# A graph-attention edge stage: the scatters follow the gathers by seven steps in place of twelve, and the copy of the input rows is issued within five steps

## The edit

`LAG` goes from 12 to 7. The scatters of step q are issued behind the gathers of step q + 7, and `agg` has 10 buffers in place of 15. The ten parts of the copy are issued two at a time in the first five steps of ScalarE's program, in place of one in each of the first ten.

```diff
-    LAG = 12
+    LAG = 7
     LA = LAG + 3
...
                 for n in range(EG + 3):
                     if n < EG:
                         turn(n)
-                    if n < 10:
-                        copy_rows(n)
+                    if n < 5:
+                        copy_rows(2 * n)
+                        copy_rows(2 * n + 1)
                     if 0 <= n - 2 < EG:
                         sums(n - 2)
```

## The program it belongs to

```python
def _L0_gnn_ref(x, edge_src, edge_dst, W, a_src, a_dst):
    h = jnp.einsum('nf,hfo->nho', x, W)
    e_s = jnp.einsum('nho,ho->nh', h, a_src)
    e_d = jnp.einsum('nho,ho->nh', h, a_dst)
    scores = jax.nn.leaky_relu(e_s[edge_src] + e_d[edge_dst], NEG_SLOPE)
    m = jax.ops.segment_max(scores, edge_dst, num_segments=N)
    ...
    alpha = ex / jnp.maximum(denom[edge_dst], 1e-09)
    msg = alpha[:, :, None] * h[edge_src]
    agg = jax.ops.segment_sum(msg, edge_dst, num_segments=N)
    return jax.nn.relu(agg).reshape(N, H * F_OUT)
...
x = x + _L0_gnn_ref(_layernorm(x, axis=-1), src, dst, L0_gnn_W, L0_gnn_a_src, L0_gnn_a_dst)
x = x + _L0_ffn_ref(_layernorm(x, axis=-1)[None], ...)[0]
```

## Where the time went without the edit

| | |
|---|---|
| time, median of 3 | 3119.75 us (3116.93 to 3120.78) |
| profiled execution | 3124.07 us, span 3122.3 us |
| PE, DVE, ACT, POOL busy | 85%, 69%, 60%, 53% of the span |
| tenth part of the copy issued; last landed | 159.8 us; about 172 us |
| edge stage's last scatter starts | 352.6 us |
| indirect DMAs of the stage on GpSimd | 158 gathers and 77 scatters in the trace |

### Its profile

How to read it: one execution, slowest core, us unless ns; L and a number is a source line. 1 busy time by engine, 2 the same in 40 slices (tenths; PEclk the granted TensorE clock), 3 DMA queues, 4 the chain that set the end, 5 groups by cost and what they waited for, 6 DMA issues and landing times. The chain is left out here.

```text
span 3122.3 us, 54788 instructions
## 1 busy us (share of the span) xinstructions
PE 2652.1 (85%) x18588; PEld 2377.4 (76%) x18588; DVE 2156.2 (69%) x6209; ACT 1881.2 (60%) x4198; POOL 1647.1 (53%) x1578
## 2 busy tenths in 40 slices
PE   6688499149999999999997788859989746999997
PEld 5566244049999999999997566637779636999997
DVE  5588478447777777777775677738967675555564
ACT  4566378336666667676764677739968634444443
POOL 7577457767777777777773555321101104456552
PEclk9878599679999999999998899979999868999999
DMA  8876687642322332432331333216746501111110
GB/s 264 294 233 218 202 224 227 234 167 59 97 66 70 122 127 76 137 124 75 128 129 40 121 102 108 83 64 218 242 164 243 187 23 31 34 45 47 47 39 31
DMA packets 160039, 401.34 MB, mean 129 GB/s; under 512 B 65286, under 2 KB 69526, under 8 KB 156880
## 3 DMA queue, kind: packets, MB, share of 16 engines
q0 software_dynamic: 94240, 193.73, 19.3%
q1 hardware_dynamic: 64896, 182.92, 18.1%
q10 hardware_dynamic: 624, 21.19, 1.8%
HBM read 596.38 MB, written 161.70 MB: 243 GB/s over the span
## 5 line engine op out<-in xcount | busy, mean ns | idle before, releaser
L1381 PE MATMUL bank<-moe_x_high,moe_w 128*128 128x256 f32 x2752 | 501.9, 284 | 4.5 <-issue 2.6
L1381 PEld LDWEIGHTS bank<-moe_x_high,moe_w 128*128 128x128 f32 x2752 | 431.6, 193 | 5.1 <-issue 2.8
L1393 PE MATMUL bank<-moe_w,moe_h_high 128*128 128x256 f32 x1376 | 396.3, 288 | 0.0
L1381 PE MATMUL bank<-moe_x_low,moe_w 128*128 128x256 f32 x1376 | 390.6, 284 | 0.0
L1395 PE MATMUL bank<-moe_w,moe_h_low 128*128 128x256 f32 x1376 | 389.4, 283 | 0.0
L1394 PE MATMUL bank<-moe_w,moe_h_high 128*128 128x256 f32 x1376 | 389.2, 283 | 0.0
L1267 ACT ACTIVATE moe_h_raw<-bank,moe_biases 128x256 f32<-128x256 f32 x688 | 358.6, 521 | 29.8 <-PE bank L1381 29.8
L1268 ACT ACTIVATE moe_h_high<-bank,moe_biases 128x256 fp32r<-128x256 f32 x688 | 362.4, 527 | 0.0
L1353 DVE TENSOR_TENSOR moe_h_low<-moe_h_raw,moe_h_high 128x256 fp32r<-128x256 f32 x688 | 278.6, 425 | 17.7 <-ACT moe_h_high L1268 6.1
L1381 PEld LDWEIGHTS bank<-moe_x_low,moe_w 128*128 128x128 f32 x1376 | 265.6, 193 | 0.0
L1394 PEld LDWEIGHTS bank<-moe_w,moe_h_high 128*128 128x128 f32 x1376 | 264.2, 192 | 0.0
(11 more groups left out here) (413 smaller groups left out, 8011.2 us busy)
## 6 DMA issues: line engine op xcount, KB each, us to landing
rt_rows<-scratch_X SPq DMA_DIRECT2D x40, 512.0 KB, 6.4
scratch_D<-moe_zeros SPq DMA_DIRECT2D x40, 512.0 KB
ns_rows<-scratch_X SPq DMA_DIRECT2D x40, 512.0 KB, 3.4
ns_dd<-scratch_D POOLq DMA_DIRECT2D x40, 512.0 KB, 4.9
nu_rows<-scratch_X SPq DMA_DIRECT2D x40, 512.0 KB, 3.5
out<-nu_base POOLq DMA_DIRECT2D x40, 512.0 KB
ge_whole<-in_moe_w SPq DMA_DIRECT2D x20, 512.0 KB, 4.2
rt_comp<-in_sh_row SPq DMA_DIRECT2D x80, 128.0 KB
```

What stands on the lines that cost most here:

```text
L1381: last = pe.matmul(bank, w1_of(k, which, c, f), xs[:, c, :], start=(c == 0 and xs is x[0] and which == 0), stop=(c == 1 and xs is x[1]))
L1393: pe.matmul(out, h[0][:, f, rows_j], w2_of(k, 0, f), start=(f == 0), stop=False)
```

## Timing with the edit

The kernel needs nearly the same time, 0.3% more.

With the change the kernel takes 3127.07 us (median of 12 runs, 3123.24 to 3132.98) against 3119.34 us before it (12 runs, 3108.96 to 3123.27). The ratio is 1.003, 95% interval 1.0019 to 1.004: slower by about 8 us. 3131 us was forecast, within 3112 to 3145.

The account below looks back on a forecast made before the run. It took the copy's landing at 120 us and GpSimd's queue behind it as the bound: last scatter 12 us late, 3120 + 12 = 3132, less a little for free DMA, 3131 us; 8 times in 10 between 3112 and 3145.

Parts of the forecast that it names:

- T: Edge stage: time when all ten copies have landed and the first scatter can start; put at 120 us, break-even about 108.
- the gate: GpSimd's queue, edge stage: the first scatter, behind the gathers of step 7, still waits until all ten copies have landed.
- half of the DMA: DMA: the copy's share from 20 us until about 92, doing 36 of its 57 us; the other 21 need 28.
- GpSimd stalls at 92 us: GpSimd's queue: it stalls at about 92 us, after the gathers of step 7; the copy then gets some 0.75 of the DMA.
- The sum behind it: Edge stage: 142 operations, 193 us, then about 3 us of landing and 48 us put the last scatter 244 us after T.
- 142 GpSimd operations: GpSimd's queue behind T, up to the last gather: 94 gathers and 48 scatters, 193 us.
- 3 us of landing: Edge stage, behind the last gather: about 3 us, ahead of the 48 us to the last scatter.
- 48 us of joining: Edge stage: the same 48 us as before the change, from turning the last gathers' rows on TensorE to the joined rows.
- T + 244: Edge stage: start of the last scatter, against 352.6 us before the change; 12 us late with T at 120.
- The strongest way to the other side: Edge stage: copy pushes gathers aside, ends near 98 us; GpSimd's idle time before step 12 goes to scatters; 3110 us.

## Review

### Why the prediction came out right, and which part of it was wrong

**The main cause.** The kernel is slower because the copy of the input rows is issued in five steps in place of ten. That part alone, with the scatters left twelve steps behind, measured 3127.09 us against 3118.69, ratio 1.0032 (1.0014 to 1.0051); the whole change measured 3127.07 us, ratio 1.003 (1.0019 to 1.004). Beyond that no effect of the shorter lag on the program's time is seen, for better or worse.

**When the copy lands.** The prediction said that the first scatter must wait for the ten parts of the copy, and put their landing, T, at 120 us. The first scatter came at 116.5, released by the copy after 10.8 us of idle time, so this wait, the gate, was right. That the size came so near has luck in it, as the steps to it were off. The prediction let the copy have half of the DMA, without a break, until GpSimd stalls at 92 us. The copy's queue had 67.5% of the engines from 20 to 92 us; GpSimd stalled at 105.7, since its gathers of step 7 waited 16.8 us for TensorE; and the last two parts were issued only at 96.0, behind the turn of step 4 (TensorE transposing its gathered rows) at 92.2. The late pipeline thus set T too. With lag 12 the last two parts went out at 86.1, and the copy was done before 110.

**The sum behind it.** The prediction counted 142 GpSimd operations, 3 us of landing and 48 us of joining behind T, so a last scatter at T + 244. With its own T of 120 that put the last scatter 12 us later than before; with 116.5 it gives 360.5, and 360.64 was measured, 8.0 us later than before. In this trace the sum also describes what happened: GpSimd had no pause from 116.5 to 307.9, and the last two turns waited 2.35 and 0.17 us for its gathers. It is nonetheless no rule. With the copy issued all at once at the head, the copies landed within 80 us, but GpSimd stood 38 us waiting for TensorE and came to its first scatter at 134.8; the last one started at 381.2, where the sum gives at most 324. With a lag of nine steps and the copy in five, GpSimd reached its first scatter at 135.8, held back by the pipeline and not by the copy, and the last one started at 357.0, where the same way of counting had given 335. The step that was wrong is the one that took the attention pipeline (TensorE, ScalarE and VectorE at work on the gathered rows) for free: the prediction let only the copy's landing and GpSimd's queue decide when the last rows are turned, and never asked when TensorE, with the copy beside it, is ready to turn them. That pipeline's bound lay within a few microseconds of the one that the prediction used, and so the time came out right, with luck.

**Why the two bounds lie so close.** Once GpSimd scatters as well as gathers, one of its steps has twelve operations and takes 16.2 us, against 13.55 for most of TensorE's steps. With lag 7 this holds from step 8 on. Its gathers of step 8 were out 23.5 us before TensorE turned them, those of the last step 3 us before. With lag 12 fewer steps carry both, and the last gather was out 15.7 us before the last turn. In return that kernel's leftover scatters held the last one back 5 us behind the joined rows. The shorter lag removes this tail and uses up the lead of the gathers.

**What the crowding does.** With the change the rows of step 4 are turned at 92.2 us in place of 67.8. An 8 KB load, issued at 76.05 us, was taken up at 88.65, 12.6 us later, with VectorE idle for 17.8 us; ahead of it were two 2.1 MB parts of the copy, issued at 71.31 on another queue, and 256 KB on its own, at 75.64. The 512 KB weight loads of the first 130 us took 17.7 us from issue to landing in place of 4.9 (medians). ScalarE's work of issuing the copy is no rival: the ten issues took 6.2 us in place of 5.1. Over the first 130 us the DMA queues of the two kernels share the 16 engines as follows, before the change:

```profile
q10 hardware_dynamic: 496, 15.95, 32.7%
q0 software_dynamic: 3840, 10.49, 26.4%
q1 hardware_dynamic: 4925, 8.86, 24.2%
```

and with it:

```profile
q10 hardware_dynamic: 624, 21.19, 47.0%
q0 software_dynamic: 3499, 9.05, 23.8%
q1 hardware_dynamic: 4298, 7.14, 17.7%
```

q10 is the copy, q0 the gathers, q1 the loads and stores: the copy gained 14 points, and both others moved fewer bytes. A packet of the copy is 44 KB (4.19 MB in 96, for two parts), one of the gathers 2.6 KB; q10 also has 144 small packets of the first 20 us, which aren't the copy's.
It is not one late transfer. When, with lag 12 and the copy in five steps, the 8 KB loads were issued two steps earlier, their 19.0 us of waits vanished and TensorE's waits for gathered rows rose from 18.0 to 32.8 us; the ratio stayed above 1 (1.0018, 1.0007 to 1.0029) and the last scatter stayed at 356.75, where it had been at 356.96.

**Why so little either way.** 24 us lost by step 4 became 8 at the end, because the copy slows the pipeline wherever it lies, before the change too. Before the change steps 5 to 10 took 18.1 us each beside it; with the copy in five steps and lag 12 they took 13.7. There 26.5 us of delay at step 5 shrank to 4.5 at step 10, and 3.1 at the last turn (303.7 against 300.6). The copy was moved, not made cheaper, and a concentrated copy costs a little more than a spread one: in the extreme, all at the head, TensorE had to wait for its first turn until 79 us, and the program took 3152 us. TensorE's granted clock falls as well, from 0.96 between 50 and 100 us before the change to 0.76 with it, and a turn's eight transposes take 1.97 us at the lower level in place of 1.09. No run here parts what this costs from the waits themselves.

**The strongest way to the other side** was said to be a copy done by 98 us that lets GpSimd use its idle time for scatters, 3110 us. With all parts at the head it was done before that, and the time was 3152: an early copy doesn't help as such, because GpSimd's idle time was waiting for TensorE (38 us in one piece there), which the copy itself delays. The gate wasn't what held GpSimd before the change either: its wait for the copy there was 1.25 us.

**What stays open.** In the profiled executions the last scatter starts at 352.6 before, 357.0 with lag 12 or lag 9 and the copy in five steps, and 360.6 with lag 7. Each is one execution, and one more or less of the pairs of slow steps at the lower clock, 4 us in all, moves the last turn by as much. The medians with lag 12 and lag 7 are equal (3127.09 and 3127.07 us). So whether the shorter lag adds its own 3.7 us in the stage is not settled. Nor is where, with lag 12, the other 4 us of the 8.4 in the program's time come from, with an interval of 4 to 16 us. Lag 7 with the copy in the old ten steps wasn't tried: by the order of the programs the first scatter would wait for parts of the copy that ScalarE issues only behind later gathers, and the kernel would stop.

### What to carry to other kernels

A bulk copy that shares the DMA engines with small transfers on the critical path is not free because it is early: measure when each step starts in its presence, and try spreading it over the steps: here ten steps took 3119 us, five 3127, and all of it at the head, with the lag at 7, 3152. When a sum along one queue gives the measured time, count the other pipeline too; only a variant in which the two bounds are far apart (here, the old lag with the new copy) tells which of them holds. Waiting for the bulk copy too late is worse than both: with the copy spread over eight steps, still at lag 7, the first scatter came 25 us later than in the change, the last one 33 us later, and the one execution took 3162 us.

### What the runs showed of the hardware

An indirect DMA of 128 rows costs about 1.35 us of GpSimd's queue in either kernel: 142 of them in 191 us with the change (from 116.5 to 307.9), 82 in 111.5 us before it (1.36 each). With the copy spread over eight steps at lag 7, 142 took 199 us (1.40 each).

The crowding reached loads that have nothing to do with the copy: with all ten parts issued from 2.08 us, the copy's queue took 73.4% of the engines over the first 80 us and the queue of the constants 6.4%, for 1.44 MB. TensorE's first turn waited for those constants until 79.06 us; before the change it had come at 16.4.

The length of a step goes with the granted clock, even with the copy long done: steps of 13.55 us at 0.87 or 1.00 stand beside pairs of 16.2 and 15.0 us at 0.79 and 0.77, before the change (256 to 287 us) as with it (237 to 268 us).
